# Key parts interleaved in DRAM and copied to 32 rows at once, values copied behind the second pair's keys

**Profiler page.** The page is one execution under the profiler, slowest core; times in us unless marked ns, Lnnn a source line. Parts: engine busy times, 40 slices in busy tenths (PEclk is TensorE's granted clock), DMA queues, the critical chain, the costliest instruction groups (busy, mean ns, idle before and its releaser), DMA issues. The chain is left out here.

```text
span 1579.5 us, 31369 instructions
## 1 busy us (share of the span) xinstructions
PE 1424.8 (90%) x12136; PEld 925.1 (59%) x12136; DVE 1127.2 (71%) x1785; ACT 793.1 (50%) x1081; POOL 75.5 (5%) x65
## 2 busy tenths in 40 slices
PE   6799567988999999989999999977988999999999
PEld 4688453444444444434444444444766999999998
DVE  7677458877898898878778979355757466655554
ACT  2344223766777777767667767802751122222221
POOL 3222100100000000000000000021000000000000
PEclk9899876989999999999899989988997999999999
DMA  5899999556575577655565643017313011011100
GB/s 194 286 392 378 288 325 138 95 67 106 88 106 96 65 115 113 101 87 91 67 107 94 102 77 39 2 49 207 96 47 108 28 54 54 29 52 53 53 0 27
DMA packets 73774, 176.64 MB, mean 112 GB/s; under 512 B 11854, under 2 KB 43610, under 8 KB 68522
## 3 DMA queue, kind: packets, MB, share of 16 engines
q1 hardware_dynamic: 73346, 174.74, 48.6%
q10 hardware_dynamic: 308, 0.26, 0.1%
HBM read 111.61 MB, written 62.00 MB: 110 GB/s over the span
## 5 line engine op out<-in xcount | busy, mean ns | idle before, releaser
L813 DVE TENSOR_REDUCE mx<-psum 128x2 f32<-128x1024 f32 x512 | 616.1, 1221 | 108.8 <-PE psum L676 101.3
L771 ACT ACTIVATE probs<-psum 128x1024 f32<-128x1024 f32 x512 | 524.3, 1025 | 209.0 <-PE psum L699 206.8
L716 PE MATMUL psum<-probs,v_st 128*17 128x256 f32 x4096 | 340.1, 397 | 2.8 <-ACT probs L771 2.5
L699 PEld LDWEIGHTS psum<-q_st,k_st 50*128 50x128 f32 x2048 | 158.5, 191 | 257.0 <-issue 152.2
L699 PE MATMUL psum<-q_st,k_st 50*128 50x256 f32 x2048 | 267.0, 339 | 26.0 <-issue 16.6
L676 PE MATMUL psum<-k_st,q_st 50*128 50x512 f32 x1024 | 238.9, 461 | 39.6 <-issue 14.6
L1470 ACT ACTIVATE hid<-psum,b_cur 128x512 f32<-128x512 f32 x128 | 88.3, 690 | 251.9 <-PE psum L1438 234.9
L1450 PEld LDWEIGHTS psum<-w_parts,hid_parts 128*128 128x128 f32 x1536 | 185.4, 192 | 0.6
L1450 PE MATMUL psum<-w_parts,hid_parts 128*128 128x256 f32 x1536 | 185.6, 283 | 0.0
L1438 PE MATMUL psum<-x_parts,w_parts 128*128 128x512 f32 x768 | 180.7, 397 | 0.0
L1438 PEld LDWEIGHTS psum<-x_parts,w_parts 128*128 128x128 f32 x768 | 146.7, 192 | 30.9 <-issue 0.3
(11 more groups left out here) (161 smaller groups left out, 1377.6 us busy)
## 6 DMA issues: line engine op xcount, KB each, us to landing
k_st<-k_parts SPq DMA_DIRECT2D x192, 256.0 KB
k_parts<-kparts SPq DMA_DIRECT2D x32, 1024.0 KB, 8.2
v_heads<-vals SPq DMA_DIRECT2D x16, 1088.0 KB, 12.3
v_st<-v_heads SPq DMA_DIRECT2D x16, 1088.0 KB, 6.2
w<-in_e_w SPq DMA_DIRECT2D x16, 1024.0 KB, 5.1
ctx_a<-in_ctxT SPq DMA_DIRECT2D x16, 512.0 KB, 5.8
ctx_b<-in_ctxT SPq DMA_DIRECT2D x16, 256.0 KB, 8.3
q_st<-q_parts SPq DMA_DIRECT2D x64, 50.0 KB
```

The lines of the kernel that those rows point to most:

```text
L699: mm = pe.matmul(psum[:, s_banks(jj) + h, k * T:k * T + T], k_st[b][rows, c * P:c * P + P], q_st[b][rows, :], start=True, stop=True)
L716: mm = pe.matmul(psum[at:at + VW, PV_BANK + of[1] % 2, 0:T], v_st[b // 2][:, c, 2 * (b % 2) + h, :], probs[:, u % RING, h, k * T:k * T + T ...
L771: act.activation(probs[:, u % RING], psum[:, s_banks(jj):s_banks(jj) + 2, :], ACT.Exp).then_inc(s["exp"], 1)
L813: v.tensor_reduce(mx[:, r % 2, jj, :], psum[:, m_banks(jj):m_banks(jj) + 2, :], AX.X, ALU.max).then_inc(s["m_read"], 1)
```

**Starting point.**

| what | us |
|---|---|
| median of three runs | 1582.59 |
| the profiled execution | 1581.28 |
| its span | 1579.5 |
| TensorE busy | 1424.8 |
| VectorE busy | 1127.2 |
| ScalarE busy | 793.1 |

**Task.**

```python
q = (query @ Wq + bq).reshape(B, Nq, H, D).transpose(0, 2, 1, 3)
k = (key_value @ Wk + bk).reshape(B, Nkv, H, D).transpose(0, 2, 1, 3)
v = (key_value @ Wv + bv).reshape(B, Nkv, H, D).transpose(0, 2, 1, 3)
attn = jnp.clip(jnp.einsum('bhqd,bhkd->bhqk', q, k) * scale, -CLAMP, CLAMP)
attn = jax.nn.softmax(attn, axis=-1)
x = jnp.einsum('bhqk,bhkd->bqhd', attn, v).reshape(B, Nq, Cq)
```

**Change tried.** In DRAM the two parts of a key feature become neighbours, and the store of the keys writes them there. The load of a head takes one copy of 512 KB to rows 0 to 31, high and low rows alternating, and one of 256 KB to rows 34 to 49, where there were three of 256 KB; the queries' high part goes to even and to odd rows. The values of a group are copied behind the keys of its second pair, where they had stood behind those of its first.

```diff
@@ load_pair
     for h in range(2):
         at = 64 * h
-        for first, part in ((0, 0), (DH, 1), (2 * DH + 2, 0)):
-            sp.dma_start(k[at + first:at + first + DH, :].bitcast(F32), k_parts[part, bass.ds(2 * p + h, 1)]).then_inc(s_kq, 16)
+        both = k_parts[bass.ds(2 * p + h, 1)].rearrange("n d s t -> (n d) s t")
+        sp.dma_start(k[at:at + 2 * DH, :].bitcast(F32), both.rearrange("d s t -> (d s) t")).then_inc(s_kq, 16)
+        sp.dma_start(k[at + 2 * DH + 2:at + 3 * DH + 2, :].bitcast(F32), both[:, 0, :]).then_inc(s_kq, 16)
         sp.dma_start(q[at:at + QROWS, :].bitcast(F32), q_parts[bass.ds(2 * p + h, 1)]).then_inc(s_kq, 16)
@@ build_program
-        k_parts = dram("k_parts", (2, NH, DH, S), F32)
+        k_parts = dram("k_parts", (NH, DH, 2, S), F32)
@@ store of the queries
-        for first, part in ((0, 0), (DH, 0), (2 * DH + 2, 1)):
+        for rows, part in ((slice(0, 2 * DH, 2), 0), (slice(1, 2 * DH, 2), 0), (slice(2 * DH + 2, QROWS), 1)):
             for c in range(FC):
                 for b in range(B):
-                    dst = q_parts.rearrange("(b c h) r t -> b c h r t", b=B, c=FC)[b, c, :, first:first + DH, :]
+                    dst = q_parts.rearrange("(b c h) r t -> b c h r t", b=B, c=FC)[b, c, :, rows, :]
@@ store of the keys
-            kd = k_parts.rearrange("s (b c h) d t -> b (h d) s c t", b=B, c=FC)
+            kd = k_parts.rearrange("(b c h) d s t -> b (h d) s c t", b=B, c=FC)
@@ cross_attention
-        KQ_DMAS = 8
+        KQ_DMAS = 6
@@ its loads
                 wait(sp, s["s_ready"], UNITS * (p - BUFS + 1))
                 load_pair(sp, k_st[b], q_st[b], p, k_parts, q_parts, s_kq[b])
-                if b % 2 == 0:
-                    wait(sp, s["pv"], UNITS * (p - BUFS + 2))
+                if b == 3 or b == 1 and not isinstance(i, int):
+                    wait(sp, s["pv"], UNITS * (p - BUFS + 1))
                     sp.dma_start(v_st[b // 2][:].rearrange("p c h w -> p (c h w)"),
```

**Forecast.** It took full DMA engines to bound the projection stage and TensorE cross-attention. First pair's load -4 us, fewer "issue" stops -8, fewer copies to issue 0: sum -12 us, giving 1571 us, range 1550 to 1589.

**After the run.** New time over old: 0.9728, so faster.

The changed kernel took 1539.22 us (median of four runs, 1534.55 to 1544.91) where the kernel before took 1581.22 us (1574.08 to 1593.42) beside it: a ratio of 0.9728, 95% interval 0.9657 to 0.9799.

The account below looks back on a forecast made before the run.

Parts of the forecast that it names:

- TensorE is the limit in cross-attention and stops at "issue", with a low clock behind: Cross-attention: TensorE busy 24.44 of 25 us in 775:800; stops of 5.87 and 2.91 us at "issue", clock then 0.80.
- I take an eighth of that back, -8 us: Cross-attention: of some 65 us lost behind its start, less DMA time and fewer "issue" stops recover an eighth, -8 us.
- The new order of the values copy "is worth nothing there": Cross-attention: DMA share is 0.57, keys and values land early, values copied two periods ahead either way, so no gain.
- A copy to 32 rows moves at up to twice the rate of one to 16: Key loads: two thirds of the keys gain from up to twice the rate, about 3.7 us per pair.
- The first pair's shorter load takes 4 us off the path: Projection stage, where the first pair's keys are loaded: only this pair's faster load is on the path, -4 us.
- The way to slower, stores that cost 10% more in the interleaved layout: Full projection stage: key stores on the path cost 10% more of some 160 us, about 1598 us; slower by over 1%: 0.07.

**Why the prediction was wrong.**

The measured outcome was 1539 us against 1581 us, 2.7% faster; the forecast was 1571 us. The main cause: TensorE's instructions arrive in packets of 16 KB through the same DMA engines as keys and values, and behind a large batch of copies issued at once the next packet comes late. In the kernel before, none came between 2 us after the start and 2 us before the end of any of the 14 runs of copies that keep the engines full for some 15 us. That stopped TensorE eight times in cross-attention, for 24.1 us in all, each time until 3.1 to 3.4 us after a packet's start, and with seven of the stops came 3 to 13 us at the low clock. The change starts the long run of copies about 2.5 us earlier against TensorE's program and makes its key part shorter, and one stop of 1.7 us is left. Issuing the second head's keys of each pair half a period later, in the otherwise untouched kernel before, took out every stop and made it 2.6% faster (1534.63 us), which shows the cause without either part of the change.

- **TensorE is the limit in cross-attention and stops at "issue", with a low clock behind: right.** It is where the gain came from. From the first maximum to the last exponential 795.7 us became 755.2 us.
- **"I take an eighth of that back, -8 us": this is the step that failed, by size.** The prediction put what stops and low clock cost cross-attention, behind its start, at some 65 us, and expected an eighth of it back through less DMA time. The stage became 40.5 us shorter, about five times the 8 us. The prediction saw the stops and never asked what ended them. The DMA view of the kernel before had it: a packet of the instruction queue comes at the end of each long run of copies, and every stop ends 3.1 to 3.4 us after such a packet's start. With that reading a small shift can remove a stop whole, and the loss does not scale with DMA time.
- **The new order of the values copy "is worth nothing there", in cross-attention: wrong, and the larger half.** It was argued from the slack of keys and values, which is indeed two periods. With the order alone the kernel took 0.980 of the time before (0.9742 to 0.9857). The order acts on another user of the same DMA engines, the instructions: keys no longer wait for the last product with the values, so the run of copies starts when 478 of the stage's matmuls have started instead of 501. With that wait put back and the new sequence kept, the kernel took 0.9966 (0.9933 to 0.9999).
- **A copy to 32 rows moves at up to twice the rate of one to 16: right in direction, and short of twice,** 1.5 to 1.7 times by an estimate from whole runs, about 3 us less per pair where 3.7 were estimated. Alone, with the layout, it gave 0.9873 (0.9806 to 0.994), through fewer stops.
- **The first pair's shorter load takes 4 us off the path: not there.** Cross-attention began at 234.93 us of the span after 231.44 before. The two traces with the copy to 32 rows begin it at 234.93 and 233.57, the five with copies to 16 rows at 226.96 to 231.44. The delay is older than the load: its first copy is issued at 167.38 us after 164.35 before, and from there to the first maximum both take about 67 us (67.6 and 67.1). So the shorter load moved nothing, and what delayed the stage ahead of it, the queries' stores to alternating rows or chance in single traces, was not tried.
- **The way to slower, stores that cost 10% more in the interleaved layout: it did not happen.** With that layout and copies to 16 rows cross-attention began at 227.42 us, within the others, and in the changed kernel the key stores land 8.1 us after their issue (median) where it was 8.2.

**What to carry to other kernels.**

A long unrolled program has one more stream on the DMA engines, its own instructions. Where TensorE stands idle for microseconds and the profile names no engine that it waits for, look in the DMA view for the instruction queue's packets and for what had been issued ahead of them. Large loads with much slack can be issued in several lots spread over the period instead of all at once: that was worth 2.6% here with no byte less. How early the data itself lands says nothing of that.

**What the runs showed of the hardware.**

- With 2.79 MB issued at once (values, keys and queries) the next instruction packet came at the end of some 15 us of full engines; with the same bytes in two lots one came after about 9 us, when the second lot had just been issued. (The Trainium skill, "DMA: Bandwidth & Descriptors", section "Queues, rings and completion order", says that an engine takes turns between the queues it has work for, packet by packet. If its packets are those of the trace, here 16 KB at most, a fetch asked for early in a run would wait for one of them; the distances of 19 to 23 us between packets do not look like it, but no row here shows when a packet was asked for, so how the engine chooses stays open.)
- TensorE goes on 2.5 to 3.9 us after the start of the instruction packet that ends its stop, in all 26 stops of seven traces; in two of them, in the kernel before, the DMA engines were still busy with copies.
- Eight stops of 1.2 to 5.9 us, 24.1 us in all, cost the stage about twice that, 49 us, as the granted clock was 0.50 for 3 to 13 us in or behind seven of them. Behind the eighth, of 2.31 us, it stayed at 1.00.
- A run of keys and queries in copies to 16 rows moved 127 GB/s of full DMA engines (121 GB/s at a share of 0.95); with two thirds of the key bytes in copies to 32 rows it was 172 (153 at 0.89).
